# One depthwise-convolution tap moved to ScalarE, with a new slot table for attention, projections and loads

### What does this kernel compute?

```python
x_ssm, res = split(x @ W_in.T)                    # 512 + 512 channels
xc = depthwise_conv(x_ssm, W_conv, 4 taps, causal) + b_conv
x_ssm = silu(xc)
dt = softplus(x_ssm @ W_dt.T + b_dt);  B = x_ssm @ W_x.T (second half)
h_t = exp(dt_t * A) * h_(t-1) + dt_t * B_t * x_t  # 16 states a channel
y = (h.sum(-1) + D * x_ssm) * silu(res)
x1 = layernorm(x + y @ W_out.T)
x2 = layernorm(x1 + attention(x1, ctx))           # 16 heads of 16, causal
out = layernorm(x2 + ffn(x2))                     # uint8/int8 rounding
```

### Which lines change?

- Convolution: the last tap and the bias, before one VectorE instruction that read the padded copy, is now a ScalarE instruction (`Identity` with scale and bias) that reads the PSUM bank, into the same buffer. VectorE keeps the three other taps, which wait for it. The `res` half's projection comes three pieces after the `x` half's, not two, since the bank has one more reader.
- Attention's sequences start at slots 4, 20, 36, 52 (before 4, 19, 36, 51); WOUT and nearly all later pieces lie one slot later in a sequence, 40 pieces in all. Consumers of RS1, X1 and X1_BIAS (from X1T on) get one slot more behind them, since those three stay where they were; RES1 moves from 5 to 6, the same piece as STATS1.
- The front bank's users (front, keys and values, dt, B) get new slots and a new order; the dt stage takes 7 pieces.
- On the DMA queue the second quarter of the next tile's B rows is issued ahead of the 16 key-block transfers, not behind them.
- The turned gates' (`YT_AT`) slots and waits follow.

```diff
@@ -382,24 +382,25 @@
 
             return SUMS * (C * t.t + c) + sum(1 if k in PAIRED else min(n - 2 * k, 2)
                                               for k in range((n + 1) // 2))
-        FRONT_AT = (7, 17, 26, 35)
+        FRONT_AT = (8, 19, 28, 39)
+        RES = 3
         FRONT_PIECES = 11
-        KV_AT = {0: 0, 15: 1, 46: 2, 50: 3}
-        DT_AT = (53, 2, 21, 39)
-        DT_PIECES = 6
-        B_AT = 48
-        ATT_AT = (4, 19, 36, 51)
-        YT_AT = {5: 0, 17: 1, 34: 2, 36: 3}
-        ATT_PIECES = 39
-
-
-
-
-        WOUT, RES1 = 4, 5
-        STATS1, RS1, X1, X1_BIAS, X1T, X1T_COPY, Q, Q_COPY = 6, 7, 8, 9, 9, 10, 11, 12
-        SCORES, MAXIMA, EXPS = (13, 16, 19, 22), (14, 17, 20, 23), (15, 18, 21, 24)
-        PT_FULL, PT_COPY, VALUES, OT_COPY = (17, 20, 23, 26), (18, 21, 24, 27), (19, 22, 25, 28), (20, 23, 26, 29)
-        OQ, ON, ONT, ONT_COPY, WO, RES2, RS2, X2 = 30, 31, 32, 33, 34, 35, 36, 38
+        KV_AT = {0: 0, 24: 1, 44: 2, 46: 3}
+        DT_AT = (53, 2, 13, 33)
+        DT_PIECES = 7
+        B_AT = 51
+        ATT_AT = (4, 20, 36, 52)
+        YT_AT = {5: 0, 20: 1, 22: 2, 36: 3}
+        ATT_PIECES = 40
+
+
+
+
+        WOUT, RES1 = 5, 6
+        STATS1, RS1, X1, X1_BIAS, X1T, X1T_COPY, Q, Q_COPY = 6, 7, 8, 9, 10, 11, 12, 13
+        SCORES, MAXIMA, EXPS = (14, 17, 20, 23), (15, 18, 21, 24), (16, 19, 22, 25)
+        PT_FULL, PT_COPY, VALUES, OT_COPY = (18, 21, 24, 27), (19, 22, 25, 28), (20, 23, 26, 29), (21, 24, 27, 30)
+        OQ, ON, ONT, ONT_COPY, WO, RES2, RS2, X2 = 31, 32, 33, 34, 35, 36, 37, 39
 
         def front_buffers(f, chunk):
 
@@ -550,9 +551,8 @@
                     sp.wait_ge(kv_full, C * t.t + C)
                     load_ctx(t.next())
                     spread_b(t.next(), 0, False)
+                    spread_b(t.next(), 1, False)
                 key_blocks(t, 0)
-                if has_next:
-                    spread_b(t.next(), 1, False)
                 if has_prev:
                     store_x2(a, 1)
                     sp.wait_ge(x1_done, B * t.t)
@@ -673,7 +673,7 @@
                             if piece == 10:
                                 silu(t.next(), chunk, has_prev)
                     at = dt_piece(p)
-                    if at and at[1] == 5 and (has_next or not at[2]):
+                    if at and at[1] == 6 and (has_next or not at[2]):
                         dt_x(t.next() if at[2] else t, at[0])
 
             nc.gpsimd.memset(KB[:, :, :, :, :], 0.0).then_inc(blocks_zero, 1)
@@ -740,17 +740,20 @@
                 z, sigmoid = front_buffers(f, chunk)
                 if piece == 1:
                     act.wait_ge(xp_full, j + 1)
-                    act.wait_ge(conv_step, TAPS * j)
+                    act.wait_ge(conv_step, PAD * j)
                     nc.scalar.copy(pad[:, :, PAD:], fb[:, :].rearrange("p (b l) -> p b l", b=B)).then_inc(x_copied, 1)
-                if piece == 3:
-                    act.wait_ge(rp_full, j + 1)
+                if piece == 2:
                     used = buffers_used(f, chunk)
                     if used is not None:
                         act.wait_ge(xg_done, used)
+                    nc.scalar.activation(z[:, 0, :], fb[:, :], ACT.Identity, bias=cb[:, chunk:chunk + 1],
+                                         scale=cw[:, chunk, TAPS - 1:TAPS]).then_inc(x_copied, 1)
+                if piece == RES + 1:
+                    act.wait_ge(rp_full, j + 1)
                     nc.scalar.copy(z[:, 1, :], fb[:, :]).then_inc(res_copied, 1)
                 if piece == 6:
                     act.wait_ge(res_copied, j + 1)
-                    act.wait_ge(conv_step, TAPS * j + TAPS)
+                    act.wait_ge(conv_step, PAD * j + PAD)
                     nc.scalar.activation(sigmoid, z, ACT.Exp, scale=-1.0).then_inc(sg_exp, 1)
                 if piece == 8:
                     act.wait_ge(sg_cut, j + 1)
@@ -770,7 +773,7 @@
                     act.wait_ge(dtp_full, j + 1)
                     act.wait_ge(dt_done, j)
                     nc.scalar.activation(e2[:, :], fb[:, :], ACT.Exp, bias=bdt[:, c:c + 1]).then_inc(dt_exp, 1)
-                if piece == 3:
+                if piece == 4:
                     act.wait_ge(dt_cut, j + 1)
                     nc.scalar.activation(e2[:, :], e2[:, :], ACT.Ln, bias=1.0).then_inc(dt_ln, 1)
 
@@ -876,7 +879,7 @@
             act.wait_ge(scan_weights, 16 * len(SCAN_WEIGHTS))
             nc.scalar.activation(A[:, :, :], A[:, :, :], ACT.Exp).then_inc(consts_a, 1)
             act.wait_ge(consts_v, N_CONSTS_V)
-            for piece in (1, 3):
+            for piece in (1, 4):
                 dt_stage(FIRST, 0, piece, False)
             for n in range(DECAY_LEAD):
                 decay(FIRST, 0, n, first=True)
@@ -1000,34 +1003,26 @@
             def front(f, chunk, piece):
                 j = C * f.t + chunk
                 z, sigmoid = front_buffers(f, chunk)
-                if 2 <= piece < 2 + TAPS:
-                    tap = TAPS + 1 - piece
-                    if piece == 2:
-                        dve.wait_ge(x_copied, j + 1)
-                        used = buffers_used(f, chunk)
-                        if used is not None:
-                            dve.wait_ge(xg_done, used)
+                if 3 <= piece < 3 + PAD:
+                    back = piece - 2
+                    if back == 1:
+                        dve.wait_ge(x_copied, 2 * j + 2)
                     else:
-                        dve.wait_ge(conv_step, TAPS * j + piece - 2)
+                        dve.wait_ge(conv_step, PAD * j + back - 1)
                     acc = z[:, 0, :].rearrange("p (b l) -> p b l", b=B)
-                    src = pad[:, :, tap:tap + L]
-                    if piece == 2:
-                        ins = nc.vector.tensor_scalar(acc, src, cw[:, chunk, tap:tap + 1], cb[:, chunk:chunk + 1],
-                                                      ALU.mult, ALU.add)
-                    else:
-                        ins = nc.vector.scalar_tensor_tensor(acc, src, cw[:, chunk, tap:tap + 1], acc,
-                                                             ALU.mult, ALU.add)
-                    ins.then_inc(conv_step, 1)
+                    tap = PAD - back
+                    nc.vector.scalar_tensor_tensor(acc, pad[:, :, tap:tap + L], cw[:, chunk, tap:tap + 1], acc,
+                                                   ALU.mult, ALU.add).then_inc(conv_step, 1)
                 if piece == 7:
                     dve.wait_ge(sg_exp, j + 1)
                     nc.vector.tensor_scalar(sigmoid, sigmoid, BIG, 0.0, ALU.min, ALU.max).then_inc(sg_cut, 1)
 
             def dt_stage(t, c, piece, has_prev):
                 j = C * t.t + c
-                if piece == 2:
+                if piece == 3:
                     dve.wait_ge(dt_exp, j + 1)
                     nc.vector.tensor_scalar(e2[:, :], e2[:, :], BIG, 0.0, ALU.min, ALU.max).then_inc(dt_cut, 1)
-                if piece == 4:
+                if piece == 5:
                     dve.wait_ge(dt_ln, j + 1)
                     if has_prev or c >= 2:
                         dve.wait_ge(dA_done, NS * (j - 1))
@@ -1140,6 +1135,7 @@
                         dt_stage(t.next() if at[2] else t, *at[:2], has_prev or at[2])
 
             dve.wait_ge(in_weights, 16 * len(IN_WEIGHTS))
+            dve.wait_ge(consts_v, 6)
             for chunk, piece in first_front_pieces():
                 front(FIRST, chunk, piece)
             dve.wait_ge(consts_a, 1)
@@ -1150,7 +1146,7 @@
             for c in range(C):
                 ins = nc.vector.tensor_scalar(diagD[:, c, :], identf[:, :], Dc[:, c:c + 1], None, ALU.mult)
             ins.then_inc(consts_v, 1)
-            for piece in (2, 4):
+            for piece in (3, 5):
                 dt_stage(FIRST, 0, piece, False)
             main_loop(dve, step)
             gate(LAST, C - 1)
@@ -1372,10 +1368,10 @@
                 i = B * a.t + b
                 if b == 0:
                     pe.wait_ge(y_done, C * a.t + C)
-                if b == B - 1:
+                if b == 2 or b == 1 and is_first(a):
                     pe.wait_ge(yt_copied, i)
-                elif b == 1 and is_first(a):
-                    pe.wait_ge(yt_copied, 1)
+                elif b == 3:
+                    pe.wait_ge(ot_copied, NG * (i - 2))
                 elif b or not is_first(a):
                     pe.wait_ge(ot_copied, NG * (i - 1))
                 for k in range(C):
@@ -1416,10 +1412,10 @@
             def weigh_values(a, b, i, g):
                 pe.wait_ge(pt_copied, NG * i + g + 1)
                 pe.wait_ge(ot_copied, NG * i + g)
-                if g == 0 and (b == 0 or b == 3 and a is not LAST):
+                if g == 0 and b < 2:
+                    pe.wait_ge(yt_copied, i + 3)
+                elif g == 0 and b == 3 and a is not LAST:
                     pe.wait_ge(yt_copied, i + 2)
-                elif g == 0 and b == 1:
```

(11 more changed lines are left out.)

### Where does the old version spend its time?

How to read it: one execution, slowest core, us unless ns; L and a number is a source line. 1 busy time by engine, 2 the same in 40 slices (tenths; PEclk the granted TensorE clock), 3 DMA queues, 4 the chain that set the end, 5 groups by cost and what they waited for, 6 DMA issues and landing times.

```text
span 1409.1 us, 21509 instructions
## 1 busy us (share of the span) xinstructions
PE 1118.2 (79%) x6297; PEld 712.5 (51%) x6306; DVE 1178.6 (84%) x1586; ACT 918.8 (65%) x1998; POOL 1032.3 (73%) x788
## 2 busy tenths in 40 slices
PE   6575569788889888888888988888888887858775
PEld 1243346555556555555556655655566554533333
DVE  4497788989998889888989898899898877348898
ACT  3355547766786678667766776677676764664574
POOL 2599989888889888978988898889888850000354
PEclk9788889899998999898999899999998999979998
DMA  5300210013001300130013001300130221100012
GB/s 174 136 0 0 108 50 4 4 54 132 4 8 55 133 4 8 54 130 7 8 54 129 7 8 54 114 8 8 54 115 9 72 70 57 32 22 1 0 46 75
DMA packets 50369, 70.83 MB, mean 50 GB/s; under 512 B 13008, under 2 KB 41040, under 8 KB 46160
## 3 DMA queue, kind: packets, MB, share of 16 engines
q1 hardware_dynamic: 50256, 69.47, 14.5%
HBM read 56.58 MB, written 8.65 MB: 46 GB/s over the span
## 4 chain that ended last, share of the span: by engine, by line
PE 29%; POOL 24%; issue 19%; DVE 16%; ACT 8%; SPq 2%; DMA 1%; DVEq 1%; POOLq 0%; ACTq 0%
POOL u L646 15%; DVE he L1054 5%; POOL he L650 4%; PE bank L1352 4%; PE bank L1403 4%; PE bank L1345 4%; POOL xg L630 3%; PE bank L1393 2%; ACT Pr L814 2%; DVE zz L1018 2%; PE bank L1441 2%; ACT bank L791 2%; DVE xg L1238 2%; PE bank L1309 2%; PE bank L1331 2%
## 5 line engine op out<-in xcount | busy, mean ns | idle before, releaser
L646 POOL TENSOR_TENSOR u<-v,Bb 128x512 f32<-128x512 f32 x512 | 674.6, 1336 | 127.2 <-DVE he L1054 98.8
L1054 DVE TENSOR_TENSOR_SCAN he<-bank,u 128x512 f32<-128x512 f32 x512 | 607.4, 1208 | 43.9 <-ACT bank L791 21.3
L791 ACT ACTIVATE bank<-dt,A 128x508 f32<-128x508 f32 x512 | 351.8, 691 | 175.2 <-DVE he L1054 170.6
L1352 PE MATMUL bank<-identf,he 128*128 128x128 f32 x1536 | 231.6, 297 | 35.7 <-POOL he L650 35.6
L1352 PEld LDWEIGHTS bank<-identf,he 128*128 128x128 f32 x1536 | 197.8, 154 | 85.3 <-POOL he L650 40.2
L650 POOL TENSOR_TENSOR he<-he 128x512 f32<-128x512 f32 x128 | 177.9, 1390 | 1.5 <-DVE he L1054 1.5
L1403 PE MATMUL bank<-KB,x1T 128*128 128x512 f32 x256 | 141.6, 635 | 21.1 <-ACT Pr L814 15.5
L814 ACT ACTIVATE Pr<-bank,nmax 128x128 f32<-128x128 f32 x512 | 146.7, 376 | 13.7 <-DVE nmax L1097 13.7
L1345 PE MATMUL bank<-xg,w_dt 128*128 128x512 f32 x256 | 121.1, 617 | 5.5 <-DVE Va L1041 3.1
L1097 DVE TENSOR_REDUCE nmax<-bank 128x4 f32<-128x512 f32 x128 | 86.3, 674 | 28.6 <-PE bank L1404 28.6
L820 ACT COPY PT<-bank 128x512 f32<-128x512 f32 x128 | 74.6, 583 | 37.1 <-PE bank L1413 35.8
(11 more groups left out here) (156 smaller groups left out, 1824.6 us busy)
## 6 DMA issues: line engine op xcount, KB each, us to landing
Bb<-b_rows SPq DMA_DIRECT2D x32, 1024.0 KB, 6.7
KB<-kT SPq DMA_DIRECT2D x512, 8.0 KB, 1.8
xT<-in_xT SPq DMA_DIRECT2D x8, 512.0 KB, 10.1
ctxT<-in_ctxT SPq DMA_DIRECT2D x8, 512.0 KB, 4.1
xres<-in_x SPq DMA_DIRECT2D x8, 512.0 KB, 6.0
x_rows<-x SPq DMA_DIRECT2D x32, 128.0 KB, 1.9
Bb<-x_rows SPq DMA_DIRECT2D x8, 512.0 KB, 8.1
xg<-in_w SPq DMA_DIRECT2D x2, 1024.0 KB, 6.4
```

The costliest lines, as they stand in the source:

```text
L646: nc.gpsimd.tensor_tensor(u[:, n % 4, :], v[:, c % 2, :], Bb[:, n, :], ALU.mult).then_inc(u_done, 1)
L791: nc.scalar.activation(dA[n % 2][:, :].rearrange("p (b l) -> p b l", b=B)[:, :, 1:], dt[:, c % 2, :].rearrange("p (b l) -> p b l", b=B)[:, ...
L1054: nc.vector.tensor_tensor_scan(he[:, n % 8, :], dA[n % 2][:, :], u[:, n % 4, :], 0.0, ALU.mult, ALU.add)\
L1352: ins = mm(ysum[:, b * L:b * L + L], he[:, state, b * L:b * L + L], identf[:, :], is_transpose=True, start=False, stop=last and b == B - 1)
```

### How long did it take before?

| | before |
|---|---|
| median of 3 runs (lowest to highest) | 1411.4 us (1408.07 to 1413.22) |
| the profiled execution's own time | 1410.95 us |
| its span in the profile | 1409.1 us |
| VectorE (DVE) busy | 1178.6 us, 84% |
| TensorE (PE) busy | 1118.2 us, 79% |
| GpSimd (POOL) busy | 1032.3 us, 73% |
| ScalarE (ACT) busy | 918.8 us, 65% |
| mean granted TensorE clock | 0.914 |
| DMA | 70.83 MB, mean 50 GB/s |

### What was expected?

VectorE was taken to set the pace: 3.5 us for the tap, nothing for ScalarE and 0.5 for two waits make 4.0 us a tile, 28 over seven tiles, about 27 in all: 1384 us, 1366 to 1406 in 8 of 10 cases.

### What happened to the run time?

New time over old: 1.0126, so slower.

| | before | after |
|---|---|---|
| median (lowest to highest) | 1410.68 us (1408.07 to 1413.22) | 1429.03 us (1426.85 to 1432.44) |
| ratio to before, 95% interval | | 1.0126 (1.0103 to 1.0150) |
| the profiled execution's own time, its span | 1410.95, 1409.1 us | 1426.85, 1425.1 us |
| first scan starts | 56.1 us | 55.4 us |
| first to last scan (the eight tiles) | 1093.0 us | 1117.4 us |

The kernel is slower by 1.3%. From the first scan to the last the profiled execution took 24.4 us more, what comes behind the last scan took 7.7 us less.

A forecast was written before the change was run, and what follows sets the result against it.

The forecast's parts named there:

- new waits, at the bank or for the third and fourth quarter of the B rows: Tile stages: later pieces and the bank's new order cost 7 us a tile against 4, ending near 1432 us; slower 0.05.
- The gain: Over the seven tiles that hold another tile's front: 4.0 us a tile, 28 us; about 27 us in all.
- start and tail together: Outside the tiles: start loses 1 to 2 us of taps, tail gets some back as later attention pieces; about 27 us in all.
- The term of the tap: VectorE's convolution: one 1.15 us instruction a chunk goes, 4.6 us a tile, of which 3.5 us counted as gain.
- As the pace is VectorE's: Tile stages: VectorE, busy 126.8 of 140 us, has the least room; its scan in each slot releases decay and drive.
- nothing for ScalarE: ScalarE in the tiles: four added instructions of about 0.6 us, 2.4 us a tile, counted as no cost.
- ScalarE's room: ScalarE in the tile stages: busy 100.4 of 140 us, 39 us of room for the 2.4 us a tile added.
- The two waits for half a microsecond: TensorE's x1 wait (11.8 us a tile) and the drive's B-row wait (6.6 us), mostly hidden: together half a microsecond a tile.
- the counter-case: Tile stages: new waits, at the bank or for B rows, cost 7 us a tile against 4, ending near 1432 us.

### Why was the prediction wrong?

**The main cause of the loss.** The first key projection moved from slot 46 to 44, while the transfers that must read the old keys first began two slots later: they are released by the second attention sequence's last scores, which moved from slot 41 to 43. Once a tile ScalarE's copy of the new keys, which stands in front of the decays, waits 3.9 us for these transfers; the scans then wait for the decays, and TensorE, whose next key projection needs the same bank, waits 5.9 us. With the semaphore of this one wait split into one for each half of the keys, and every instruction in its changed place, the kernel took 1400.5 us in place of 1429.0, a ratio to before of 0.9936 in place of 1.0126: the wait costs 1.9%, 27 us, more than the whole loss.

**The step that failed.** The prediction gave slower a chance of 1 in 20, by "new waits, at the bank or for the third and fourth quarter of the B rows". It looked for new waits where a transfer or a bank was written too late, and not where a buffer is overwritten, at the transfers out of `kT`. The place was in the diff (44 for 46 in the table of projections, 20 for 19 and one more step in the attention table), and the trace before had its slack: in the fifth tile the last block transfer was issued from 710.3 us on and landed 1.8 us later, and the keys were copied at 714.4, so 2.3 us were left. Two slots on each side, 2.2 us each, are by estimate 8.8 us of swing, far more than that. The price named for such a case, 7 us a tile against a gain of 4, was too high; the wait made 3.7 to 3.9 us a tile. That the time named for that case, 1432 us, came out within 3 us of the measured one is luck: half the price stands against a third of the gain.

**The gain was mis-sized as well.** 4.0 us a tile were expected, 27 us in all. With the key wait split the changed kernel gained 0.64%, 9 us, and in its profile none of it lies in the tiles: they took 1092.9 us against 1093.0, the tail 252.9 against 260.0, and the start 53.7 against 56.1. The prediction took start and tail together to cost about 1 us of the gain; the tail became 7 us shorter, and no run shows why. The start also came out at 54.6 us in a kernel that differs from the one before only at slot 44, so of its 2.4 us some is spread. The two misses together, 27 us of wait and 18 us of gain that didn't come, are the 45 us between 1384 and 1429.

**The term of the tap (3.5 of 4.6 us a tile).** "As the pace is VectorE's" is the step that failed here. With the new table and the split wait VectorE was busy 733.9 us in six tiles in place of 755.9, 3.7 us a tile less, about what was counted, and a tile took 142.2 us in both: the freed time became idle time of VectorE, which waited 18.2 us for TensorE's sums, 8.6 us for an attention result of TensorE and 24.7 us for decays (18.4 before). Being busy 84% of the span did not make it the engine that sets the pace. The page before pointed that way: of the chain of work that ended last, followed back through what released each step, VectorE's own work was 16%.

```profile
PE 29%; POOL 24%; issue 19%; DVE 16%; ACT 8%; SPq 2%; DMA 1%; DVEq 1%; POOLq 0%; ACTq 0%
```

With the old table even the busy time did not fall. The tap alone on ScalarE gave nothing: ratio 1.0011 (0.9991 to 1.0030). The 1.16 us that the profile showed for the removed instruction was not all its own time; the fastest took 0.59 us, and the longer ones ended 0.28 us after a GpSimd instruction. With it gone, the other taps went from 973 to 1165 ns in the mean, and a clamp of the dt stage from 946 to 1162 ns. With the tap left out on both engines the ratio was 0.9879, 17 us, so "nothing for ScalarE" failed too, at least in part (VectorE's three instructions differ a little in form between these two kernels). Its instruction took 0.80 us, not the 0.6 of the copy that it was read from, 3.2 us a tile in place of 2.4.

**ScalarE's room.** "39 us of room" a tile was true as a mean and of no use at the slots that matter: ScalarE's program is in order, and its copies, exponentials and the new tap stand in front of decays that the scan needs soon. The key copy is the case that was measured; what the others cost was not isolated.

**The two waits for half a microsecond.** TensorE's wait for x1 (69.0 us over six tiles) and the wait of GpSimd's drive for the B rows (24.0 us) were counted at 0.5 us a tile together. They nearly vanished, and the first 32 slots of a tile are 5.4 us shorter. Part of TensorE's wait only moved: it waits 20.1 us for ScalarE's copy of the transposed x1, one step on, where no wait over 2.4 us in all stood before. And the slots from 32 on gave all of it back even with the key wait split: 12.3 us in place of 10.0 in slots 40 to 44, 7.5 in place of 5.5 in slots 44 to 48, 19.5 in place of 18.7 in slots 32 to 40. What fills slots 40 to 48 there stays open. One piece of that, a 3 us wait of VectorE for TensorE's sums once a tile, was removed by moving one projection by a slot, and the kernel became no faster (0.9950 against 0.9936). So half a microsecond, as a balance, was still too much; the parts were larger and cancelled.

**What was right:** the form of the counter-case, a wait behind the new table that costs more than the gain, and that the waits for x1 and for the B rows would shrink.

### What carries over to other kernels?

When a table of slots is moved, take each buffer that is overwritten and count, on both sides, how far the last reader's end and the writer moved; a reader that is a chain of DMAs counts with its whole issue time (16 x 0.63 us here). A wait's price is not its length: 3.9 us a tile on ScalarE cost 27 us over the kernel where the bank's next user followed two slots later, and about as long a wait cost 5 us by the median (13 in the execution that was traced) where it followed four slots later. Before an instruction's mean is booked as a saving, look at its spread (0.72 to 1.8 us for a tap here): a part that is a wait for a shared resource can go to the next instruction in line. And before an engine's busy time is booked at all, look whether the chain of work that ended last runs through it.

### What did the runs show of the hardware?

- VectorE's taps, with two inputs in SBUF, took 0.72 us at the least. With the tap on ScalarE and the old table 40 of 62 took longer, and each of these ended about 0.55 us after the end of a GpSimd instruction. Instructions with one input in SBUF did the same with 0.28 us. The scan, with one input in PSUM, kept 1.21 us (1.19 to 1.23) throughout.
- After TensorE had stood idle for 5.85 us its granted clock was 0.58 of full speed on average over the next 3.5 us, near the lower of its two levels (1.2 of 2.4 GHz), and four matmuls took 3.41 us where the same four had taken 1.88. That is no price of the key wait: in the kernel with the split wait TensorE had stood only 1.80 us there, the clock was 0.50 (711 to 714 us) and the four matmuls took 3.78 us, and in the kernel before it was 0.50 at 708 to 711 us and 0.59 at 711 to 714.
